# Rows of the weight stream padded to multiples of 4096 bytes in HBM (8-core recommender kernel)

**Trace summary.** One profiled execution on the slowest core, in us unless ns is written; L12 is line 12 of the kernel. 1 busy time (PEld: TensorE's weight loads), 2 busy tenths in 40 slices (PEclk: granted clock), 3 DMA queues, 4 the chain that ended last, 5 costly groups with the idle time before them and its releaser, 6 DMA issues.

```text
span 424.1 us, 4546 instructions; the slowest of 8 cores (413.3 to 424.1 us)
## 1 busy us (share of the span) xinstructions
PE 393.7 (93%) x1815; PEld 349.6 (82%) x1815; DVE 328.6 (77%) x236; ACT 268.4 (63%) x220; POOL 56.1 (13%) x38
## 2 busy tenths in 40 slices
PE   0776699999999999999999899999999989999998
PEld 0555389999988998999998699899998876799996
DVE  1578778878756986497995679599699869997794
ACT  3476657566626854767770775687675689566680
POOL 2888740000000000101330000010000000000000
PEclk9999678888888888888889999999999999999999
DMA  8999999999999999999689989999999999999980
GB/s 225 323 334 317 323 332 355 339 349 335 341 346 323 323 343 322 345 342 315 241 310 322 339 286 350 325 337 341 348 334 339 328 346 343 332 330 349 337 301 2
DMA packets 17999, 135.43 MB, mean 319 GB/s; under 512 B 2373, under 2 KB 3414, under 8 KB 5430
## 3 DMA queue, kind: packets, MB, share of 16 engines
q1 hardware_dynamic: 17054, 134.16, 93.4%
q0 software_dynamic: 896, 0.92, 1.0%
q10 hardware_dynamic: 28, 0.05, 0.1%
HBM read 135.00 MB, written 0.13 MB: 319 GB/s over the span
## 4 chain that ended last, share of the span: by engine, by line
PE 81%; DVE 8%; DMA 7%; ACT 2%; issue 0%; SPq 0%; ACTq 0%
PE ps L592 76%; DMA raw<-stream 7%; DVE w_lo L529 7%; ACT w_hi L423 2%; PE ps L557 2%; DVE xT_hi L509 2%; PE ps L564 1%; PE ps L703 1%; PE ps L718 1%; PE ps L763 0%; PE ps L640 0%; DVE hT_lo L447 0%; PE ps L650 0%; PE ps L692 0%; SPq L295 0%
## 5 line engine op out<-in xcount | busy, mean ns | idle before, releaser
L529 DVE TENSOR_TENSOR w_lo<-raw,w_hi 128x2624 fp32r<-128x2624 f32 (+8 forms) x146 | 288.6, 2022 | 67.3 <-ACT w_hi L423 67.1
L423 ACT CAST w_hi<-raw 128x2624 fp32r<-128x2624 f32 (+8 forms) x146 | 238.4, 1678 | 59.8 <-DMA raw<-stream 53.2
L592 PE MATMUL ps<-w_hi,xT_hi 128*128 128x438 f32 (+3 forms) x252 | 62.6, 386 | 1.7 <-ACT w_hi L423 1.7
L592 PE MATMUL ps<-w_lo,xT_hi 128*128 128x438 f32 (+3 forms) x252 | 61.0, 379 | 0.2 <-DVE w_lo L529 0.2
L592 PE MATMUL ps<-w_hi,xT_lo 128*128 128x438 f32 (+3 forms) x252 | 60.6, 377 | 0.0
L592 PE MATMUL ps<-w_hi,x0T_hi 128*128 128x438 f32 (+2 forms) x193 | 57.9, 390 | 0.0
L592 PE MATMUL ps<-w_hi,x0T_lo 128*128 128x438 f32 (+2 forms) x193 | 57.0, 386 | 0.0
L592 PEld LDWEIGHTS ps<-w_hi,xT_hi 128*128 128x128 f32 (+1 forms) x252 | 48.6, 203 | 6.1 <-issue 4.1
L592 PEld LDWEIGHTS ps<-w_lo,xT_hi 128*128 128x128 f32 (+1 forms) x252 | 49.7, 203 | 3.0 <-DVE w_lo L529 1.0
L592 PEld LDWEIGHTS ps<-w_hi,xT_lo 128*128 128x128 f32 (+1 forms) x252 | 50.0, 203 | 2.0
L592 PE MATMUL ps<-w_lo,x0T_hi 128*128 128x438 f32 (+2 forms) x193 | 51.0, 386 | 0.0
(11 more groups left out here) (68 smaller groups left out, 187.1 us busy)
## 6 DMA issues: line engine op xcount, KB each, us to landing
raw<-stream SPq DMA_DIRECT2D x60, 1312.0 KB, 10.9
raw<-stream SPq DMA_DIRECT2D x17, 1313.0 KB, 15.4
raw<-stream SPq DMA_DIRECT2D x17, 1024.0 KB, 11.2
raw<-stream SPq DMA_DIRECT2D x4, 1280.0 KB, 14.8
raw<-stream SPq DMA_DIRECT2D x6, 438.0 KB, 16.8
raw<-stream SPq DMA_DIRECT2D x3, 656.0 KB, 9.0
raw<-stream SPq DMA_DIRECT2D x1, 657.0 KB, 10.0
raw<-stream SPq DMA_DIRECT2D x3, 219.0 KB, 15.7
```

Of the source, the lines that this page charges most:

```text
L423: nc.scalar.copy(slot(w_hi, i, a, b), slot(raw, i, a, b)).then_inc(s_hi, 1)
L529: nc.vector.tensor_tensor(slot(w_lo, i, a, b), slot(raw, i, a, b), slot(w_hi, i, a, b), ALU.subtract).then_inc(s_lo, 1)
L592: return nc.tensor.matmul(ps[:, ph.bank0 + c, 0:n], st[where, pos, :], moving[where, a:a + n], start=start, stop=stop, skip_group_check=ph ...
```

**Starting point.**

| | us |
|---|---|
| median of 3 runs | 425.01 (423.72 to 425.62) |
| the profiled execution's own time | 425.87 |
| its span (the slowest core, core 2) | 424.1 |
| spans of the eight cores | 413.3 to 424.1 |
| TensorE busy in the span | 393.7 (93%) |
| VectorE busy | 328.6 (77%) |
| ScalarE busy | 268.4 (63%) |
| mean granted TensorE clock, core 2 and core 0 | 0.912 and 0.992 |
| bytes moved on core 2 | 135.43 MB, mean 319 GB/s |

**Computes.**

```python
x = x0
for i in range(4):
    x = x0 * (x @ Wc[i] + bc[i]) + x          # Wc: (4, 2624, 2624)
h = relu(x0 @ W0 + b0)                        # W0: (2624, 1024)
for i in range(3):
    h = relu(h @ Wh[i] + bh[i])               # Wh: (3, 1024, 1024)
return sigmoid(concatenate([x, h], -1) @ Wf + bf)
```

**Change tried.** The host rounds each row of each transfer up to a multiple of PAGE = 1024 floats, 4096 bytes, in `stream`, and fills up with zeros. The source of each transfer becomes the first b - a columns of these longer rows. A row of 10496 bytes begins every 12288 bytes, one of 8192 bytes every 8192 bytes, as before.

```diff
--- before.py
+++ after.py
@@ -15,7 +15,7 @@
 NUM0, CAT0 = 2 * EMB, (2 + N_NUM) * EMB
 NUM_TILES = (CAT0 - NUM0 + P - 1) // P
 L3_COLS = D + 2
-SLOT = 2640
+SLOT, PAGE = 2640, 1024
 RAW, HEADS = 7, 4
 BANK = 512
 BLOCK = 32
@@ -124,11 +124,18 @@
             TILES += [(PH[INSIDE[(_name, _t)]], _k) for _k in range(PH[INSIDE[(_name, _t)]].n_tiles)]
         TILES.append((PH[_name], _t))
 
-PIECES_BEFORE, PE_BEFORE, AT_STREAM = [0], [0], [0]
+def in_stream(a, b):
+
+    return -(-(b - a) // PAGE) * PAGE
+
+
+PIECES_BEFORE, PE_BEFORE, AT_STREAM, _at_stream = [0], [0], {}, 0
 for _ph, _t in TILES:
     PIECES_BEFORE.append(PIECES_BEFORE[-1] + len(_ph.splits(_t)))
     PE_BEFORE.append(PE_BEFORE[-1] + (_ph.spans[_t][1] - _ph.spans[_t][0] if _ph.closes(_t) else 1))
-    AT_STREAM.append(AT_STREAM[-1] + P * len(_ph.tiles[_t]) * _ph.width(_t))
+    for _n, (_a, _b) in enumerate(_ph.transfers(_t)):
+        AT_STREAM[(len(PE_BEFORE) - 2, _n)] = _at_stream
+        _at_stream += P * in_stream(_a, _b)
 IN_LOADS = [i for i, (_ph, _t) in enumerate(TILES) if len(_ph.transfers(_t)) > 1]
 
 BIAS_ROW0, _row = {}, 0
@@ -318,7 +325,8 @@
                     sp.dma_start(fw_cross[FW_ROWS:P, 0:L3_COLS].bitcast(f32), bias_dram[:, r0:r0 + L3_COLS]
                                  ).then_inc(s_l3_bias, 16)
                 for n, (a, b) in enumerate(ph.transfers(t)):
-                    src = stream[AT_STREAM[i] + P * a:AT_STREAM[i] + P * b].rearrange("(p c) -> p c", p=P)
+                    at = AT_STREAM[(i, n)]
+                    src = stream[at:at + P * in_stream(a, b)].rearrange("(p c) -> p c", p=P)[:, 0:b - a]
                     sp.dma_start(slot(raw, i, a, b), src).then_inc(loaded(i, n)[0], 16)
             sp.wait_ge(s_res, 1)
             sp.dma_start(out.rearrange("p c -> c p"), res[:]).then_inc(s_stored, 16)
@@ -792,7 +800,10 @@
         else:
             tile = np.concatenate([w[row:row + P, ph.col0 + ph.at[c0]:ph.col0 + ph.at[c1]] for row, _ in ph.tiles[t]],
                                   axis=1)
-        blocks += [tile[:, a:b].reshape(-1) for a, b in ph.transfers(t)]
+        for a, b in ph.transfers(t):
+            block = np.zeros((P, in_stream(a, b)), f4)
+            block[:, :b - a] = tile[:, a:b]
+            blocks.append(block.reshape(-1))
     stream = np.concatenate(blocks)
 
     bias = np.zeros((N_BIAS_ROWS, P), f4)
```

**Predicted.** The prediction took the weight stream together with TensorE to bound the kernel. Up to 3 us saved on core 0, and 0.6 plus perhaps 2 us on core 2, made about 2.5 us together, giving 422.5 us, between 410 and 433.

**After the run.** The edit cost 1.5% of the run time.

The changed kernel takes 431.19 us (median of 6 runs, 430.26 us at the lowest), the kernel before 424.54 us; the ratio is 1.0146, with a 95% interval of 1.0119 to 1.0174. The change costs 1.5%, about 6.6 us by the medians. (One run took 454.37 us, with four cores at a granted clock of 0.81, and is left out of the ratio.)

What follows compares the result with a forecast made beforehand.

Steps and rivals of the forecast that it cites:

- the stream bounds the kernel together with TensorE: Whole kernel: each core reads 134.16 MB of weights, with DMA engines busy 0.9 or more in nearly every slice.
- between 320 and 350 GB/s: Weight stream, whole kernel: the rate at which each core was said to read it.
- mostly bound by TensorE: Slowest core, core 2: 76% of its chain on TensorE at line 592, 7% waiting for the weight stream.
- the stream goes 2% faster: Weight stream: saves up to 3 us on core 0, about 2.5 us together; faster by over 0.5% had chance 0.44.
- two windows at 358 and 362 GB/s: Core 0, about 336 to 344 us: 8192-byte rows taken to move faster than the long stretch's 341 GB/s; perhaps chance.
- a third of the difference: Long rows: a third of the 5 to 6% rate difference to 8192-byte rows assumed real, making the stream 2% faster.
- only the beginnings of the long rows move: Long rows in HBM: each touches three 4096-byte blocks instead of 3.5 on average; bytes, packets, waits and engine work stay.
- The way to the slower side: Whole stream: used block parts collide in memory, 331 for 341 GB/s, 12 us longer, 434 us; slower by over 0.5%: 0.26.

**Why the prediction was wrong.**

The prediction was 422.5 us, 2.5 us less than before; the kernel took 431.19 us. Rows of the weight stream were given gaps in HBM so that each begins at a multiple of 4096 bytes.

**What bounds the kernel: half right.** The prediction said that the stream bounds the kernel together with TensorE. The runs bear out the part on the stream: from 60 to 400 us the DMA share is 0.99 to 1.00, and the cores move 334 to 338 GB/s on the mean in every profile but the first. (The prediction's "between 320 and 350 GB/s" for the whole kernel was too narrow: its own row has slices at 225, 241, 286 and 355.) The reading that the slowest core is mostly bound by TensorE (7% of its chain on the stream, 76% on the products) came from one execution in which two cores had a granted clock of 0.912. In a second profile of the same kernel, with all clocks at 0.972 or more, the slowest core spends 37% of its chain on the stream. The Trainium skill, page "HBM Reference", section "Specifications (TRN2)", gives about 358 GB/s as the share of one core; the 337 GB/s that each of eight cores kept up here from 60 to 290 us are 6% under it.

**The step that failed: "the stream goes 2% faster", taken from two windows at 358 and 362 GB/s.** The prediction took them for rows of 8192 bytes, whose pitch is two blocks of 4096, and hoped that the long rows would gain a third of the difference by their new pitch. Over all transfers and cores the packets of 8192 bytes took 382 ns, or 343 GB/s with 16 engines, and those of 10496 bytes 500 ns, or 336 GB/s: 2% apart and not 5 to 6%. And the pitch does not bring even that: at a pitch of 12288 the packets of 10496 bytes took 501 ns, against 500 ns without gaps. With only the rows from 10240 bytes on padded the kernel took 426.62 us, 1.0011 times the kernel before (0.9984 to 1.0039). Windows of 4 us on one core were no ground for a term of the sum. The prediction also said that only the beginnings of the long rows move; it left out the rows whose pitch grows most, those of four half-width tiles, from 5248 to 8192 bytes, and gave them no term.

**The way to the slower side was named, at 434 us, with the wrong mechanism.** That its figure lies near the measured 431.19 is luck. It said that all rows beginning alike and never reading the end of their last block would slow the whole stream by 3%. From 60 to 290 us, where nearly all the bytes are in long rows and rows of 8192 bytes, the cores moved 337 GB/s with and without the gaps. With a pitch of 16384 bytes for the long rows, where every fourth block is never read, the kernel took 432.37 us and the long packets 506 ns, 1% more; with 20480 bytes it took 431.48 us and they took 501 ns. The Trainium skill, page "DMA: Bandwidth & Descriptors", section "Latency and other measured facts", tells of row pitches at large powers of two, from 2 MiB on, that cost up to about half of the rate; the pitch of 16 KiB is far under that, and the 1% of the long packets is what it cost here. Starting each padded row 256 bytes further on took off half of the loss (1.0067), so where rows begin has a share in it, but not by way of the long rows' unread ends.

**What the loss is made of.** The main cause is the padding of the stream itself, which makes it arrive later, and it does so in a few places. To keep the gathers out of it, both kernels were run with index columns that don't repeat, so that no gather stalls: the padded kernel took 427.10 us and the unpadded one 423.18 us, 1.05% (from 1.0042 and 0.9938, each uncertain by 0.002) of the 1.46% measured; the mean over cores and runs was 423.5 against 419.4 us. The stream ends 2.2 us later in these profiles. It loses 0.9 us in the first 60 us and 2.3 us in two stretches of 16 us, from 290 and from 330 us on, in which two of the four half-width tiles move: 314 GB/s in both, with every core at 320 or less, in place of 339 and 337, with every core at 332 or more. With the usual indices the change shows the same, 314 and 314 in place of 340 and 336. From 60 to 290 us it loses nothing (338 GB/s against 337), and at the end it gains 0.9 us back. The DMA engines stay busy all the while, to a share of 0.97 or more; the half-width packets take 307 against 246 ns, and between 334 and 344 us the long packets beside them take 534 against 488. The spans grow by 3.5 us in these profiles, 1.3 us more than the end of the stream moved; what takes that time behind the last packet was not looked for.

The second part is the gathers. Four of the 28 gathers of embedding rows (the first, fourth, twelfth and twenty-first) read one row over a hundred times, because most of their indices lie over the end of the table and are clamped to its last row. Such a gather can take all 16 DMA engines for 2.5 us: the changed kernel moved 49 GB/s on core 0 between 11 and 14 us, in place of 303 with indices that don't repeat. In the second profile of before that happened on four of the eight cores, in the changed kernel on all eight, with a different gather (the first) on four of them. Taking the repeating indices out gained 0.6% before the change and 1.0% after it, so that 0.4 of the 1.46% are put down to it; with the intervals of the four ratios it may be nothing or 0.8. The mean over cores and runs says the same with less noise: the change costs 5.8 us with the usual indices and 4.1 us with the others, which leaves about 1.7 us. That the padding changes the picture by moving the tables in memory against the stream is likely, since nothing else of the gathers changed, but it was not tried.

**What stays open.** Padding the rows of 10240 bytes and more alone cost 0.1%, padding the shorter ones alone 0.2% (1.0019, 0.9997 to 1.004), and both together 1.5%; by the mean over cores and runs 1.5, 1.0 and 5.8 us. That is more than their sum. The traces tell where a part of it arises: in the two stretches with half-width tiles the cores moved 341 and 333 GB/s with the long rows padded, 330 and 337 with the short ones, and 314 and 314 with both. They don't tell why the memory gives less to half-width rows with gaps when the long rows beside them have gaps as well; starting the padded rows 256 bytes further on brought 336 and 324, and the pitches of 16384 and 20480 bytes 330 to 332. Each of these rates is from one profile of eight cores, and only the dip of the change was seen in two. The added packet time of the half-width rows is a poor measure of it: with the short rows alone padded these packets took 300 ns too and the time hardly moved. And padding the four half-width tiles alone cost more (1.008) than all short rows, with gathers stalled for 4 to 5 us on four cores (spans of 425.6 against 419.3 us). So a layout in which only 2.7 of 134 MB are spaced out, and what lies behind them shifted, differs by 0.8% in time.

**What to carry to other kernels.**

On a kernel whose DMA engines are full from end to end, a new layout of its data in HBM can move the time by 1% and more with the same bytes, packets and engine work (the ones tried here cost 0.1 to 1.7%, and none gained), so time it against the old one on the same chip, several times, before a reason is believed. Look at the other queues too: a small gather whose indices are mostly clamped to one row can stop the large stream for microseconds, at a DMA share that looks healthy; compare GB/s with the share in narrow windows, and on all cores, since a dip on one core can be chance where the same dip on eight is not. And before a chain of waits is trusted, compare the clock and span of all cores: the slowest core, at a granted clock of 0.912, had 7% of its chain on the stream where at 0.976 it had 37%.

**What the runs showed of the hardware.**

- A gather that reads one 256-byte row for most of its 128 indices took up to 2.5 us of packet time on all 16 engines, with single packets of 2048 bytes at up to 4.0 us; without repetition a gather took 0.14 us on the mean. In one such case the core moved 49 GB/s for 3 us, at a DMA share of 0.95. The gather of the item column repeats as much and never stalled.
- In most profiles these stalls were on one core of each pair of neighbours (0 and 1, 2 and 3, and so on): cores 1, 3, 4 and 6 in the second profile of the kernel before, 1, 2, 4 and 6 with the half-width tiles padded. With the change they were on every core.
- Cores with the same program and no such stall still end up to 5.6 us apart (417.5 to 423.1 us in the kernel before with indices that don't repeat).
- Rows of 5248 bytes read with gaps of 2944 bytes take 12 to 25% longer a packet than without gaps (280 to 313 against 250 ns); rows of 10496 bytes with gaps of 1792 or 9984 bytes take no longer (501 against 500 ns), with gaps of 5888 bytes 1% longer (506 ns).
- While such half-width rows are read beside long rows with gaps of 1792 bytes, a core moves 314 GB/s in place of 336 to 340, with its DMA share at 0.97 or more.
